# Window attention with TensorE's steps as a loop of four-tile steps, one store for q, k, x and turned v, and evictions of 1024 columns

### What is the reference?

```python
def attention(x, Wq, Wkv, Wo, bo, pos_emb):          # x already group-normalised
    x = jnp.roll(x, shift=(-4, -4), axis=(1, 2))
    x_inp = x.reshape(nw, L, c)                      # nw windows as the kernel is given them, L = 64, c = 64
    q = (x_inp @ Wq).reshape(nw, HEADS, L, DH) * SCALE
    k, v = jnp.split(x_inp @ Wkv, 2, axis=-1)        # each reshaped (nw, HEADS, L, DH), with no transpose
    sim = jnp.einsum('bhid,bhjd->bhij', q, k) + pos_emb
    out = jnp.einsum('bhij,bhjd->bhid', jax.nn.softmax(sim, axis=-1), v)
    out = out.reshape(nw, L, HEADS * DH) @ Wo + bo
    return jnp.roll(out.reshape(b, h, w, c), shift=(4, 4), axis=(1, 2))

y = x + attention(group_norm(x, G=32), Wq, Wkv, Wo, bo, pos_emb)
```

### What was edited?

A step is now four tiles, and there are 18 of them. TensorE's program is unrolled for the first two turns and the last two, and one loop in between; semaphores that it waits for are counted down at the end of each turn. q, k, x in 16 bits and turned v have one place each (before, two). x is loaded once into one of six buffers and serves the projections, the residual and the output. The two banks of a pair are one tensor, evicted by one instruction of 1024 columns (q: two of 512). Transposes work on the 64 rows of one set. Groups of q and k hold two slices of one step (before, one slice of two steps). VectorE takes two of four evictions of turned probabilities, one of four of q, and all of the sums; GpSimd's half sums are gone. v is turned in 32 transfers a step.

The core of the diff:

```diff
-TILES = 3
+TILES = 4
+XBUF = 6
+TURN = (
+    ("t", -1, 1, 1), ("t", -1, 0, 2), ("s", 0, 0, 3), ("t", -1, 2, 0), ("o", -1, 0, 1),
+    ("o", -1, 1, 3), ("s", 0, 1, 2), ("t", -1, 3, 1), ("o", -1, 2, 3), ("o", -1, 3, 0),
+    ("s", 0, 2, 1), ("s", 0, 3, 3), ("out", -1, 0, 0), ("v", 1, 0, 1), ("v", 1, 1, 2),
+    ("q", 1, 1, 3), ("k", 1, 0, 0), ("k", 1, 1, 1), ("q", 1, 0, 2), ("q", 1, 2, 3),
+    ("k", 1, 2, 0), ("k", 1, 3, 1), ("q", 1, 3, 2), ("v", 1, 3, 3), ("v", 1, 2, 0))
...
-        q_sb = sb("q_sb", [P, 2, SETS, PAIR_TILES, HEADS, L])
-        k_sb = sb("k_sb", [P, 2, SETS, PAIR_TILES, HEADS, L])
+        x_sb = sb("x_sb", [P, XBUF, TILES, EVEN, UNIT_TOK, WIN, HPAIRS])
+        x_f16 = sb("x_f16", [P, 2, TILES, EVEN, UNIT_TOK, WIN, HPAIRS], F16)
+        q_sb = sb("q_sb", [P, SETS, TILES * EVEN * HPAIRS, SLICES, UNIT_TOK])
+        k_sb = sb("k_sb", [P, SETS, SLICES, TILES, EVEN, HPAIRS, UNIT_TOK])
...
-                for s in range(SLICES):
-                    piece = SLICES * step + s
-                    turned = v_turned[piece % V_FLYING]
-                    wait(sp, turned, 16 * (piece // V_FLYING))
-                    sp.dma_start(v_sb[s:P:SLICES, step % 2].rearrange("p h a b d -> p h (a b d)"),
-                                 v_tok[:, step % 2, s].rearrange("p a b d -> p (a b d)")).then_inc(turned, 16)
+                for s in range(SLICES):
+                    for e in range(EVEN):
+                        at = e * L + s * UNIT_TOK
+                        sp.dma_start(v_sb[at:at + UNIT_TOK, half].rearrange("p w h a b d -> p (w h) (a b d)"),
+                                     v_tok[e * L:(e + 1) * L, step % 2, s, half].rearrange(
+                                         "p a b d -> p (a b d)")).then_inc(v_ready[half], 16)
...
-                for half in range(2):
-                    for h in range(HALF):
-                        last = nc.tensor.transpose(banks_of(use)[half][:, h * P:(h + 1) * P],
-                                                   probs[:, slot % 2, half * HALF + h].rearrange("p w j -> p (w j)"),
-                                                   ident[:, :])
+                for w in range(WIN):
+                    for hp in range(HPAIRS):
+                        for st in range(SETS):
+                            r = slice(st * L, (st + 1) * L)
+                            at = (w * HPAIRS + hp) * L
+                            h = w * HEADS + hp * EVEN
+                            last = nc.tensor.transpose(banks_of(use)[:, st, at:at + L],
+                                                       probs[r, tile, h:h + EVEN].rearrange("p h j -> p (h j)"),
+                                                       ident[r, st * L:(st + 1) * L])
...
-                        last = mm(banks_of(use)[st][w * DH:(w + 1) * DH, 0:PAIR_TOK], w_qkv[r, w_part, col:col + DH],
-                                  xqk[r, pair % 2, x_part, w * PAIR_TOK:(w + 1) * PAIR_TOK],
+                            last = mm(banks_of(use)[w * DH:(w + 1) * DH, st, two * SET_TOK:(two + 1) * SET_TOK],
+                                      w_qkv[r, w_part, col:col + DH],
+                                      x_f16[r, x_part, :, :, :, w].rearrange("p a e t h -> p (a e) h t"),
...
-                        last = mm(banks_of(use)[st][w * C:(w + 1) * C, 0:SET_TOK], w_out[r, s, :],
-                                  o_sb[r, s, w].rearrange("p a h t -> p (a h t)"),
+                        last = mm(banks_of(use)[st * C:(st + 1) * C, w, 0:SET_TOK], w_out[r, s, :],
+                                  o_sb[r, st, :, :, :, s, :].rearrange("p a e h t -> p (a e) t h"),
...
+            def one_turn(turn):
+                transposes(turn - 1, 1, turn)
+                transposes(turn - 1, 0, turn)
+                scores(turn, 0, turn)
+                transposes(turn - 1, 2, turn)
+                weigh(turn - 1, 0, turn)
+                weigh(turn - 1, 1, turn)
+                scores(turn, 1, turn)
+                transposes(turn - 1, 3, turn)
+                weigh(turn - 1, 2, turn)
+                weigh(turn - 1, 3, turn)
+                scores(turn, 2, turn)
+                scores(turn, 3, turn)
+                output(turn - 1, turn)
+                begin_projections(turn + 1)
+                project_v(turn + 1, 0, turn)
...
+                project_v(turn + 1, 2, turn)
+                settle(turn)
+
+            one_turn(-1)
+            one_turn(0)
+            with nc.Fori(1, STEPS - 1, engines=[mybir.EngineType.PE], hint_back_edge=True,
+                         head_slot={mybir.EngineType.PE: 0}):
+                one_turn(1)
+            one_turn(STEPS - 1)
+            one_turn(STEPS)
```

More of the change, by code:

```diff
@@ L63 @@
[L63 to L76, removed]
-def ring_uses(steps):
[L81 to L117, removed]
@@ L120, in build, with uses_of_turn @@
-def build(nc, x_ch, x_pairs, x_steps, x_out, wq, wkv, wo, bo, pos, out):
-    STEPS = x_out.shape[0]
-    PAIRS_OF_STEPS = STEPS // 2
+FIRST_OF_HALF = (0, 2)
+LAST_OF_HALF = (1, 3)
+LAST_OF_STEP = 3
+V_READ_BY_EXP = (-1, 1)
+Y_DONE_BY_MAX = 8
+LOW_DONE_BY_SUB = -1
+NORM_AHEAD = 4
+TURN = (
[5 rows of a table added]
+def uses_of_turn(turn, steps):
+    for kind, ahead, n, pair in TURN:
+        if 0 <= turn + ahead < steps:
+            yield (kind, turn + ahead, n), pair
+def ring_uses(steps):
+    number, pair_of, before, taken = {}, {}, {}, []
+    count = [0] * PAIRS
+    for turn in range(-1, steps + 1):
+        taken.append([max(0, c - 1) for c in count])
+        for use, pair in uses_of_turn(turn, steps):
+            number[use] = len(number)
+            pair_of[use] = pair
+            before[use] = count[pair]
+            count[pair] += 1
+    taken.append([max(0, c - 1) for c in count])
+    return number, pair_of, before, taken
@@ L123, in build @@
+def build(nc, x_ch, x_steps, wq, wkv, wo, bo, pos, out):
+    STEPS = x_steps.shape[0]
     SLOTS = TILES * STEPS
@@ L185, in build @@
[L185 to L195, removed]
+        s_pos = sb("s_pos", [P, 2, WIN, HEADS, L])
@@ L255, in wait_turned, with wait_filled @@
[L255 to L261, removed]
+            return ring_free[pair_of[use]]
+        def wait_filled(eng, *uses):
+            wait(eng, ring_filled, max(number[use] for use in uses) + 1)
         def is_slot(slot):
             return 0 <= slot < SLOTS
-        def part(step, which):
-            return part_ahead(step, which, STEPS)
@@ new lines, in read_q @@
+        def read_q(step, n, eng):
+            if not is_step(step):
+                return
+            use = ("q", step, n)
+            read_before = [("s", step - 1, TILES - 1)] if step >= 1 else []
+            wait_filled(eng, use, *read_before)
+            for two in range(GROUP_SL):
+                last = copy(eng, q_sb[:, :, :, n * GROUP_SL + two],
+                            banks_of(use)[:, :, two * SET_TOK:(two + 1) * SET_TOK].rearrange(
+                                "p b (u t) -> p b u t", t=UNIT_TOK))
+            last.then_inc(free_of(use), 1)
@@ new lines, in read_k, with read_pt @@
+        def read_k(step, n, eng):
+            if not is_step(step):
+                return
+            use = ("k", step, n)
+            read_before = [("s", step - 1, TILES - 1)] if step >= 1 else []
+            wait_filled(eng, use, *read_before)
+            copy(eng, k_sb[:, :, n * GROUP_SL:(n + 1) * GROUP_SL].rearrange("p b s a e h t -> p b (s a e h t)"),
+                 banks_of(use)[:, :, :]).then_inc(free_of(use), 1)
+        def read_pt(step, tile, eng):
+            if not is_step(step):
+                return
+            use = ("t", step, tile)
+            slot = TILES * step + tile
+            read_before = [("o", *divmod(slot - 2, TILES))] if slot >= 2 else []
+            wait_filled(eng, use, *read_before)
+            copy(eng, pt_sb[:, tile % 2].rearrange("p b w h i -> p b (w h i)"),
+                 banks_of(use)[:, :, :]).then_inc(free_of(use), 1)
@@ new lines, in read_o @@
+        def read_o(step, tile, eng):
+            if not is_step(step):
+                return
+            use = ("o", step, tile)
+            read_before = [("out", step - 1, 0)] if step >= 1 else []
+            wait_filled(eng, use, *read_before)
+            copy(eng, o_sb[:, :, tile].rearrange("p b e h s t -> p e b (h s t)"),
+                 banks_of(use)[:, :, :].rearrange("p e (b n) -> p e b n", b=SETS)).then_inc(free_of(use), 1)
+        OUT_LOADS = WIN + SETS
+        TURN_PIECES = SLICES * EVEN
@@ L281, in _ @@
         def _(sp):
[L282 to L290, removed]
@@ new lines, in turn_v @@
+            def turn_v(step, half):
+                if not is_step(step):
+                    return
+                wait(sp, exp_made, max(1, TILES * step + V_READ_BY_EXP[half]))
+                if step >= 1:
+                    wait_filled(sp, ("o", step - 1, LAST_OF_HALF[half]))
+                for s in range(SLICES):
[4 more added lines that the diff above has]
```

(173 more changed lines are left out.)

623 lines of the change are left out of this document (178 added, 445 removed).

### What does the profiler show before the change?

The page is one execution under the profiler, slowest core; times in us unless marked ns, Lnnn a source line. Parts: engine busy times, 40 slices in busy tenths (PEclk is TensorE's granted clock), DMA queues, the critical chain, the costliest instruction groups (busy, mean ns, idle before and its releaser), DMA issues.

```text
span 541.1 us, 31828 instructions; the slowest of 8 cores (530.2 to 541.1 us)
## 1 busy us (share of the span) xinstructions
PE 462.1 (85%) x14074; PEld 348.7 (64%) x14074; DVE 396.7 (73%) x777; ACT 414.3 (77%) x859; POOL 384.8 (71%) x402
## 2 busy tenths in 40 slices
PE   0006989998889999999999999999899999999875
PEld 0003557766677677777777777676677777777764
DVE  2875697866678787887977887697686797696750
ACT  0106889887869888888888899898698889788643
POOL 0003299866959969878878879778678879777881
PEclk9999999998999999999999999999899999999988
DMA  8992553461534452453454345336144535324500
GB/s 203 328 313 83 163 134 85 112 165 51 144 91 128 143 152 80 130 164 88 126 148 114 107 143 160 97 106 191 51 119 120 149 93 164 87 78 138 151 2 32
DMA packets 44169, 69.42 MB, mean 128 GB/s; under 512 B 6016, under 2 KB 39808, under 8 KB 44032
## 3 DMA queue, kind: packets, MB, share of 16 engines
q1 hardware_dynamic: 42336, 66.08, 42.7%
q10 hardware_dynamic: 1696, 1.31, 0.9%
HBM read 24.90 MB, written 4.72 MB: 55 GB/s over the span
## 4 chain that ended last, share of the span: by engine, by line
PE 76%; DMA 7%; issue 6%; POOL 4%; ACT 4%; DVE 2%; SPq 0%; ACTq 0%; DVEq 0%; POOLq 0%
PE ring L769 17%; PE ring L837 13%; PE ring L854 12%; PE ring L818 12%; PE ring L804 12%; PE ring L758 9%; DMA k_sb<-x_ch 6%; POOL probs L373 2%; POOL e_in L354 2%; DVE stats L596 1%; ACT q_sb L477 1%; DMA v_sb<-v_tok 1%; ACT v_tok L501 1%; ACT e_sb L521 1%; POOL e_half L364 0%
## 5 line engine op out<-in xcount | busy, mean ns | idle before, releaser
L354 POOL TENSOR_TENSOR e_in<-s_pos,row_max 128x512 f32<-128x512 f32 x144 | 148.2, 1043 | 42.0 <-DVE row_max L668 38.9
L373 POOL TENSOR_TENSOR probs<-e_sb,row_inv 128x512 f32<-128x512 f32 x144 | 147.4, 1044 | 2.4 <-DVE row_inv L686 2.4
L769 PE MATMUL ring<-xqk,w_qkv 64*64 64x384 f16 x2304 | 121.6, 329 | 9.4 <-issue 8.3
L544 ACT ACTIVATE o_sb<-ring 128x512 f32<-128x512 f32 x144 | 79.2, 611 | 40.5 <-PE ring L837 39.8
L659 DVE TENSOR_TENSOR s_pos<-ring,pos_up 128x512 f32<-128x512 f32 x144 | 92.7, 684 | 13.9 <-PE ring L804 13.0
L501 ACT ACTIVATE v_tok<-ring 128x512 f32<-128x512 f32 x144 | 78.9, 610 | 28.0 <-PE ring L758 17.6
L521 ACT ACTIVATE e_sb<-e_in 128x512 f32<-128x512 f32 x144 | 92.6, 667 | 7.4 <-POOL e_in L354 7.4
L837 PEld LDWEIGHTS ring<-pt_sb,v_sb 64*64 64x64 f32 x4608 | 76.1, 135 | 31.4 <-issue 30.1
L837 PE MATMUL ring<-pt_sb,v_sb 64*64 64x64 f32 x4608 | 85.9, 221 | 10.8 <-issue 9.3
L644 DVE COPY k_sb<-ring 128x384 f32<-128x384 f32 x144 | 71.3, 551 | 31.7 <-PE ring L769 31.6
L668 DVE TENSOR_REDUCE row_max<-s_pos 128x8 f32<-128x512 f32 x144 | 93.3, 676 | 0.0
(11 more groups left out here) (41 smaller groups left out, 323.9 us busy)
## 6 DMA issues: line engine op xcount, KB each, us to landing
v_sb<-v_tok SPq DMA_DIRECT2D x192, 192.0 KB, 3.4
k_sb<-x_ch SPq DMA_DIRECT2D x18, 512.0 KB, 9.0
xv_in<-x_steps SPq DMA_DIRECT2D x24, 192.0 KB, 3.5
xqk_in<-x_pairs SPq DMA_DIRECT2D x12, 384.0 KB, 5.3
res<-x_out SPq DMA_DIRECT2D x24, 192.0 KB, 3.8
out<-y_sb SPq DMA_DIRECT2D x24, 192.0 KB, 3.7
k_sb<-wkv ACTq DMA_DIRECT2D x2, 256.0 KB, 11.0
k_sb<-wq ACTq DMA_DIRECT2D x2, 128.0 KB, 8.9
```

The lines of the kernel that those rows point to most:

```text
L354: pool.tensor_tensor(e_in[:, w], s_pos[:, w], row_max[:, w, :, None].broadcast_to([P, HEADS, L]), ALU.subtract).then_inc(sub_made, 1)
L373: pool.tensor_tensor(probs[:, par, :, w, :], e_sb[:, par, w], row_inv[:, par, w, :, None].broadcast_to([P, HEADS, L]), ALU.mult).then_inc( ...
L769: last = mm(banks_of(use)[st][w * DH:(w + 1) * DH, 0:PAIR_TOK], w_qkv[r, w_part, col:col + DH], xqk[r, pair % 2, x_part, w * PAIR_TOK:(w + ...
```

### How fast was the old version?

| what | before |
|---|---|
| median of the runs | 536.02 us |
| span of the profiled execution (slowest core) | 541.1 us |
| spans of the eight cores | 530.2 to 541.1 us |
| TensorE (PE) busy | 462.1 us, 85% |
| VectorE (DVE) busy | 396.7 us, 73% |
| ScalarE (ACT) busy | 414.3 us, 77% |
| GpSimd (POOL) busy | 384.8 us, 71% |
| DMA moved | 69.42 MB |

### Did it help?

The edit cost 64.7% of the run time.

The changed kernel takes 885.45 us (median of 4 runs, 884.4 to 886.62) where the kernel before takes 536.71 in the same comparison: 1.647 times as long, 95% interval 1.639 to 1.655.

What follows compares the result with a forecast made beforehand. The prediction took the kernel to be bound by TensorE, with VectorE nearly level after the change. At 6.2 us a tile, 72 tiles save 34 us: 536 less 34 is 502 us, range 484 to 530.

Steps and rivals of the forecast that it cites:

- The step that failed: TensorE's products: the change leaves the columns of every projection, score, weighing and output product as they are.
- the strongest way to slower: Strided reads of q, k, x, o and v's turning hold TensorE up: 6.9 us a tile, 553 us; slower 0.14.
- The turning of v: 32 transfers a step of four tiles, where eight a step of three, each 3.4 us to land, may delay TensorE.
- TensorE's own saving: Transposes on half the rows, in pairs, cost half of 1.12 us a tile; TensorE needs about 5.8, was busy 6.37.
- the 0.4 that was set aside: TensorE and VectorE, nearly level, wait for each other in a fixed order: 6.2 us a tile against TensorE's 5.8.
- VectorE: Gets fuller, from 5.17 to about 5.65 us a tile; operations of 1024 columns take about 1.2 us.
- Start and drain: Before and after the steady tiles: keep about what they cost, and the statistics ahead of the loop stay.
- the loop: Steady tiles go from 6.67 to 6.2 us: 72 tiles times 0.47 us, 34 us off.

### Why was the prediction wrong?

The forecast was 502 us, 484 to 530; the measured time was 885.45, and the kernel before took 536.71.

**The main cause.** The changed kernel lays x out so that one copy serves q, k, v and the residual, and then has the products of q and k read it in steps: each 2-byte column lies 16 bytes behind the last. A group of four such products takes 453 ns at either level of the clock (granted 1.00 and 0.50), and 112.5 ns with neighbouring columns at the high one. With those reads alone put back to neighbours (the columns then come in another order, so this measures the cost and is not a finished kernel) it took 639.68 us, 246 less; with the same jumps put into the old kernel, and nothing else, that took 836.5 us, 1.55 times as long. The output product reads 4-byte columns 256 bytes apart, and that doubles it, from 70.6 to 136.4 us. TensorE's busy time grew by 348 us. The rows of these two products grew by 339; the products of v took 19 more, part of them at the low clock (78.3 for 59.0 us), and the transposes gave 27 back. (Rows of different products overlap a little, so they don't add up to the 348 exactly.)

**The step that failed.** The forecast said that the change leaves the columns of every projection, score, weighing and output product as they are, and took their time to stay. The number of columns stays; the time of one does not. The access pattern stood in the diff, and the forecast named strided reads as the strongest way to slower, but priced them together with the turning of v at 6.9 us a tile and 553 us. They made 11.0 us a tile (a turn of 44.1 us for four). Nothing in the trace of the kernel before gave a price for a jumping read, as it had none, and the 6.9 was a guess put in the place of a row. A cost without a row should have widened the range and taken more than 0.14 of the chances.

**The turning of v.** Named in the same sentence, and real, but hidden in the changed kernel: its turn is so long that v is there in time. With neighbouring columns read in both places, TensorE waited 58.7 us for v in 11 waits and the kernel took 615.22 us. The 32 transfers of a turn held the queue for 21 us of a turn of 24. With 16 transfers of twice the size, each to twice as many partitions, it took 543.29 us and with v not turned at all 544.42, so those 72 us were the turning. Whether the smaller number or the wider spread over the DMA engines (their busy share went from 0.58 to 1.13) mended it is not shown.

**TensorE's own saving.** Forecast: transposes at half of 1.12 us a tile, TensorE busy 5.8 us a tile, and 6.2 a tile with the waits. Measured on a core at the high clock, with both reads and the transfers changed as in the runs: transposes 19.5 us for 28 tiles, 0.70 us; TensorE busy 156.1 of 160 us in turns of 23.5 us, 5.7 us a tile; and 5.9 with the waits. The transposes save 0.42, not 0.56; the busy time came out right to 0.1, and the waits cost half of the 0.4 that was set aside.

**VectorE.** Forecast 5.65 us a tile; measured 154.7 of 160 us in turns of 23.5, which is 5.7. An operation of 1024 columns took 1.20 us, as worked out from 412 and 676 ns. In the kernel as changed this cannot be seen, VectorE being 51% busy.

**Start and drain.** Forecast to stay. Before, the slowest core spent 541.1 less 72 x 6.67, 61 us, outside its steady tiles; with reads and transfers changed the kernel spends 520.5 less 72 x 5.88, 97 us, on a core at the high clock, so 36 more. Of these, TensorE waits 6.8 us for the normalised x in its first turns and sits 21 us in idle that the profile puts down to issue, all of it up to the first pass of the loop and behind its last; the kernel before had about 4 us of that idle outside its steady stretch. The rest of the 36 is not broken down. So two terms missed in opposite directions: the loop gave 57 us (72 x 0.79) where 34 were forecast, and start and drain took 36 back where nothing was. That leaves some 20 us of gain on a core at the high clock, and cores at a lower clock took most of that back: even with reads and transfers changed the kernel takes 543.29 us beside 538.36, so nothing to speak of is left of the forecast gain of 34.

**What stays open.** The slowest core of that run was each time one at a lower clock. In one execution the cores at a mean clock of 0.96 took 520.5 to 525.9 us and those at 0.90 to 0.92 took 532.3 to 535.7; in two others two cores at 0.85 to 0.86 took 545 to 548. So 10 to 25 us of the time belong to the lower clock. It came in all 10 executions of the two runs with v's turning changed or left out, and in 3 of 14 of the kernel before, which then took 556 to 584 us. Whether the fuller TensorE brings it on more often, or something outside it, wasn't tried.

### What carries over to other kernels?

When a layout is shared among more readers, write down for each product the byte step between one column of its moving operand and the next, and treat a step to another 16 bytes at every column as four times the time (2-byte columns, four products at once) until a run says otherwise; putting the permutation into an eviction by an engine with time to spare is the place to look, though no run here tried it. A wait can hide behind a slower engine: add up how long the queue is held by the transfers of a turn, look at how many DMA engines they keep busy, and hold it against the turn that you hope for, not the one that you have. A single edit in each direction, the jump taken out of the new kernel and put into the old, settles such a cause in two runs.

### What did the runs show of the hardware?

- The time of a group of four products of 256 columns of 2 bytes at the high clock: 112.5 ns for neighbours, 116 ns for columns 4 bytes apart, 226 ns for pairs in different 16 bytes, 453 ns for single ones, at a clock of 1.00 and of 0.50 alike. For 4-byte columns, runs of 8 read as fast as neighbours (226 ns a group), single ones at half the pace (459 ns). In all the slower cases each new place of 16 bytes took about 1.8 ns.
- The granted clock fell from 1.00 to 0.50 while TensorE's row was 100% busy with jumping reads, in the new kernel and in the old one. The Trainium skill (TensorE: Matmul & The Clock Gate, "Part 1: The HAM clock gate") has the clock follow how busy the engine has been. By that, a row that is 100% busy in the profile would keep its clock, and here it did not; with neighbours, the same products in the same order ran at 1.00.
- On the slowest core of the kernel with reads and transfers changed, the granted clock stood at 0.81, between the two levels, in every stretch looked at from 230 to 272 us, with TensorE 100% busy: the 48 groups of q and k took 6.50 us instead of 5.47, 1.19 times as long. The kernel before had 0.98 or more on all cores of its profiled execution. Why is open.
- A transfer from SBUF to SBUF in pieces of 1 KB held its queue for about 0.65 us both with 64 KB to 8 partitions (21.03 us for 32) and with 128 KB to 16 (10.31 us for 16). The busy share of the 16 DMA engines was 0.58 in the first case and 1.13 in the second. Straight copies of 1 MB to 128 partitions held it for 2.2 us each (4.46 us for 2).
